# One-hots stored once and read back in the attention passes, node work taken tile by tile

### Which function is being tuned?

```python
def _spline_conv(x, src, dst, u, W, root, b):
    h0, h1 = x @ W[0], x @ W[1]
    msg = (1.0 - u) * h0[src] + u * h1[src]
    agg = segment_sum(msg, dst, n) / jnp.maximum(deg, 1.0)[:, None]
    return agg + x @ root + b
...
for l in range(L):                                   # L = 3, R = 16, H = 4
    ht = jnp.einsum('nd,rdo->nro', h, W_rel[l])
    h_rel = segment_sum(ht[src, etype], dst, n) + h @ W_loop[l] + b_rel[l]
    z = (h @ W_gat[l]).reshape(n, H, DH)
    el, er = jnp.sum(z * attn_l[l], -1), jnp.sum(z * attn_r[l], -1)
    e = leaky_relu(el[src] + er[dst], 0.2)
    ex = jnp.exp(e - segment_max(e, dst, n)[dst])
    alpha = ex / segment_sum(ex, dst, n)[dst]
    h_gat = segment_sum(alpha[:, :, None] * z[src], dst, n).reshape(n, D) + b_gat[l]
    hc = jnp.concatenate([h_rel, h_gat], 1) @ W_fuse + b_fuse
    if l == 0:
        hc = hc * sigmoid(jnp.concatenate([hc, avg], 1) @ W_gate + b_gate)
    h = jax.nn.relu(hc)
```

### What was edited?

The spline pass, which builds the same one-hots, copies them to bfloat16, transposes them, and stores both in a table in DRAM, 256 KB a group. The attention passes load both from it: the transposed ones once the look-ups of the step before have read their buffers, the plain ones once their buffer is free, and ScalarE widens the plain ones to float32. Building, narrowing and transposing are gone from these passes. The look-up for the next step stands ahead of the products of the step's first group instead of at its end. The plan of node work goes by single tiles: denominator, fusion and gate (or output) of one tile all fall in one step, its relation rows in the next.

The diff, cut to its core. In the spline pass (`halve_hot`, `turn_hot` and `store_hot` follow each group):

```diff
         ps = ph.ps("ps", [P, 2, 4, P])
+        halved, hot_turned, hot_kept = ph.sem("halved"), ph.sem("hot_turned"), ph.sem("hot_kept")
+        hot_stored = [ph.sem(f"hot_stored{k}") for k in range(2)]
+        hb = ph.sb("hb", [P, 2, 2, TPG, WIN], BF16)
+        ps_hot = ph.ps("ps_hot", [P, 4 * P])[:, 0:TPG * P // 2].bitcast(BF16).rearrange("p (t e) -> p t e", e=P)
+        e.halved = halved
...
+
+                def turn_hot(g):
+                    pe.wait_ge(halved, g + 1)
+                    if g:
+                        pe.wait_ge(hot_kept, g)
+                    for j in range(TPG):
+                        t = nc.tensor.transpose(ps_hot[:, j, :], hb[:, g % 2, 0, j, :], n.identb[:, :])
+                    t.then_inc(hot_turned, 1)
+
                 for part, order in orders:
                     with part.only(pe):
                         for kind, q in order:
                             if kind == "group":
                                 e.multiply(pe, q)
+                                if q not in (0, NG):
+                                    turn_hot(q - 1)
+                            elif kind == "flush":
+                                turn_hot(q)
...
+
+                def halve_hot(g):
+                    act.wait_ge(e.hot, g + 1)
+                    if g >= 2:
+                        act.wait_ge(hot_stored[g % 2], 16 * (g // 2))
+                    nc.scalar.copy(hb[:, g % 2, 0, :, :], e.oh[:, g % HOTS, :, 0, :]).then_inc(halved, 1)
+
+                def store_hot(g):
+                    act.wait_ge(hot_turned, g + 1)
+                    nc.scalar.copy(hb[:, g % 2, 1, :, :], ps_hot).then_inc(hot_kept, 1)
+                    act.wait_ge(hot_kept, g + 1)
+                    act.wait_ge(halved, g + 1)
+                    act.dma_start(hot_table[g], hb[:, g % 2, :, :, :].rearrange("p a t e -> p (a t e)")).then_inc(hot_stored[g % 2], 16)
+
...
+                                if q not in (0, NG):
+                                    store_hot(q - 1)
+                            elif kind == "flush":
+                                store_hot(q)
+                                for k in range(2):
+                                    act.wait_ge(hot_stored[k], 16 * ((q + 2 - k) // 2))
```

The plan of an attention pass:

```diff
-    chain_of = ["den", "fuse"] + ["gate"] * (l == 0) + ["out"] * (l == LAYERS - 1)
     with_tiles, n_steps = l < LAYERS - 1, NG // RING
...
-
-    tail = drain(splits[n_steps], pending, waiting)
-    redo = drain([], [(kind, q) for q in range(len(CS)) for kind in chain_of], [])
-    return kinds, takes, tiles, splits, tail, redo
-
-
-def attend_layer(nc, n, l, table, er_table, table_next, er_next, flag_table, x_table, w_rel, ht, ht_next, out):
+    closing = {0: ["gate", "late"], LAYERS - 1: ["out", "late"]}.get(l, [])
+    chains, tiles, splits = ([None] * (n_steps + 1) for _ in range(3))
+    t = 0
+    for step in range(1, n_steps):
+        if t < NTABLE and RING * (step - 1) + 1 >= ready_after((t, 1)):
+            chains[step] = (t, 1)
+            if with_tiles:
+                tiles[step + 1], splits[min(step + 2, n_steps)] = t, t
+            t += 1
+    chunks = [(u, 1) for u in range(t)] + ([(t, NTABLE - t)] if t < NTABLE else [])
+
+    def whole(c):
+        return [(kind, c) for kind in ["take", "den", "fuse"] + closing]
+
+    def tiles_of(c):
+        return [(kind, u) for u in range(c[0], c[0] + c[1]) for kind in ("tile", "split")] if with_tiles else []
+
+    tail = []
+    if chains[n_steps - 1] and closing:
+        tail.append(("late", chains[n_steps - 1]))
+    if tiles[n_steps - 1] is not None:
+        tail.append(("split", tiles[n_steps - 1]))
+    if t < NTABLE:
+        tail += whole(chunks[-1])[0:2]
+    if tiles[n_steps] is not None:
+        tail += [("tile", tiles[n_steps]), ("split", tiles[n_steps])]
+    if t < NTABLE:
+        tail += whole(chunks[-1])[2:] + tiles_of(chunks[-1])
+    redo = []
+    for c in CS:
+        redo += whole(c) + tiles_of(c)
+    splits[n_steps] = None
```

Loads, look-up, widening and the order within a step:

```diff
                         sp.dma_start(erw[:, g0 % (2 * RING), :], er_table[bass.ds(base, WIN), :]).then_inc(er_in[g0 % (2 * RING)], 16)
+                        sp.wait_ge(er_done, g0 + RING + 1)
+                        sp.dma_start(oht[:, s, :, :].rearrange("p t e -> p (t e)"), hot_table[g0, :, TPG * WIN:2 * TPG * WIN]).then_inc(oht_in[s], 16)
+                    for s in range(RING):
+                        g0 = st * RING + s
+                        k = g0 % (2 * RING)
+                        sp.wait_ge(used[k], g0 // (2 * RING) + 1)
+                        sp.dma_start(ohb[:, k, :, :].rearrange("p t e -> p (t e)"), hot_table[g0, :, 0:TPG * WIN]).then_inc(ohb_in[k], 16)
 
                 def store(kind, q):
...
-                def turn_hot(i, p, s):
-                    c = 4 * p + s
-                    pe.wait_ge(half_hot, i * 8 + (c + 1))
-                    pe.wait_ge(hot_t, i * 8 + (c + 2))
+                def look_up(i, p):
                     pe.wait_ge(x_ready, i * 2 + (p + 1))
-                    for j in range(TPG):
-                        t = nc.tensor.transpose(ps_t[:, j, :], ohb[:, RING * p + s, j, :], n.identb[:, :])
-                    t.then_inc(hot_turned, 1)
-
-                def look_up(i, p):
-                    pe.wait_ge(hot_t, i * 8 + (4 * p + 6))
-                    pe.wait_ge(scaled, i * 8 + (4 * p + RING))
-                    pe.wait_ge(parted, i * 2 + p)
                     for s in range(RING):
                         pe.wait_ge(er_in[RING * p + s], i * 16 + 16)
+                        pe.wait_ge(oht_in[s], i * 32 + (p * 16 + 16))
                         for j in range(TPG):
                             q = (s * TPG + j) * H * PARTS
                             mm = nc.tensor.matmul(er_ps[:, q:q + H * PARTS], oht[:, s, j, :], erw[:, RING * p + s, :], start=True, stop=True)
                         mm.then_inc(er_done, 1)
 
                 def step(i, p, first, final):
-                    new_tiles = now(tiles, i, p)
+                    new_tiles, chain = now(tiles, i, p), now(chains, i, p)
                     pe.wait_ge(x_ready, i * 2 + (p + 2))
...
+                        node("den", c)
                     if not first:
                         multiply(*before(i, p), 2)
                     pe.wait_ge(grown, i * 2 + (p + 1))
...
-                    for kind, q in now(kinds, i, p):
-                        node(kind, q)
+                    for c in chain:
+                        node("fuse", c)
                     for t in new_tiles:
                         quarter(t, 1)
+                    if not final:
+                        look_up(*after(i, p))
                     multiply(i, p, 0)
                     for t in new_tiles:
                         quarter(t, 2)
-                    if not final:
-                        turn_hot(*after(i, p), 0)
+                    for c in chain:
+                        for kind in closing:
+                            node(kind, c)
                     multiply(i, p, 1)
-                    if not final:
-                        for s in range(1, RING):
-                            turn_hot(*after(i, p), s)
                     for t in new_tiles:
                         quarter(t, 3)
-                    if not final:
-                        look_up(*after(i, p))
                     for t in new_tiles:
...
-                def look_up(i, p, new_tiles):
-                    def keep_turned(s):
-                        c = 4 * p + s
-                        act.wait_ge(hot_turned, i * 8 + (c + 1))
-                        act.wait_ge(er_done, i * 8 + (c + 1 + RING))
-                        nc.scalar.copy(oht[:, s, :, :], ps_t[:, :, :]).then_inc(hot_t, 1)
-
+                def widen(i, p, new_tiles, chain):
                     for s in range(RING):
-                        act.wait_ge(hot[p], i * RING + (s + 1))
-                        nc.scalar.copy(ohb[:, RING * p + s, :, :], oh[:, RING * p + s, :, :]).then_inc(half_hot, 1)
-                        if s:
-                            keep_turned(s - 1)
-                        else:
+                        k = RING * p + s
+                        act.wait_ge(ohb_in[k], i * 16 + 16)
+                        act.wait_ge(used[k], i + 1)
+                        nc.scalar.copy(oh[:, k, :, :], ohb[:, k, :, :]).then_inc(hot[p], 1)
+                        if s == 0:
                             for t in new_tiles:
                                 keep_quarter(t, 2)
-                    keep_turned(RING - 1)
+                            for c in chain:
+                                node("gate", c)
 
...
-                iota = ps_iota.unsqueeze(1).to_broadcast([P, TPG, WIN])
-
-                def build(i, p, s):
-                    k = RING * p + s
-                    dstl = n.c_dstl[:, bass.ds(i * (2 * RING * TPG) + k * TPG, TPG)].unsqueeze(2).to_broadcast([P, TPG, WIN])
-                    dve.wait_ge(used[k], i + 1)
```

(86 more changed lines are left out.)

27 lines of the change are left out of this document (13 added, 14 removed).

### What does the profiler show before the change?

How to read it: one execution, slowest core, us unless ns; L and a number is a source line. 1 busy time by engine, 2 the same in 40 slices (tenths; PEclk the granted TensorE clock), 3 DMA queues, 4 the chain that set the end, 5 groups by cost and what they waited for, 6 DMA issues and landing times. The chain is left out here.

```text
span 4192.4 us, 51351 instructions
## 1 busy us (share of the span) xinstructions
PE 2701.6 (64%) x15601; PEld 2089.4 (50%) x15601; DVE 2290.5 (55%) x5882; ACT 866.1 (21%) x1429; POOL 2783.8 (66%) x2930
## 2 busy tenths in 40 slices
PE   2565555656656666455665578887478877477776
PEld 2555543444434454333442566664366655366665
DVE  4233335444445545223334677874577776477776
ACT  1000010000000110111123234444224444322221
POOL 2777757777767777477773777771577773477773
PEclk8777777787778888667667789999789999778888
DMA  3222211222212222124435446664446664544442
GB/s 99 53 55 58 56 46 51 55 58 56 56 47 58 58 58 63 38 67 128 129 108 201 124 110 194 197 204 192 136 109 187 205 205 170 176 110 111 109 110 64
DMA packets 212183, 451.68 MB, mean 108 GB/s; under 512 B 110466, under 2 KB 130482, under 8 KB 202236
## 3 DMA queue, kind: packets, MB, share of 16 engines
q0 software_dynamic: 113152, 261.74, 24.3%
q10 hardware_dynamic: 14788, 106.26, 6.6%
q1 hardware_dynamic: 83926, 79.92, 5.8%
HBM read 277.80 MB, written 169.90 MB: 107 GB/s over the span
## 5 line engine op out<-in xcount | busy, mean ns | idle before, releaser
L1554 POOL DMA_INDIRECT att_g<-g_table,c_i x1248 | 1203.8, 965 | 690.8 <-issue 368.0
L663 POOL DMA_INDIRECT conv_g<-h_table,c_src x832 | 788.0, 947 | 299.7 <-issue 238.9
L696 PE MATMUL conv_sums<-conv_oh,conv_g 128*128 128x256 f32 x1664 | 569.0, 502 | 405.4 <-DMA conv_g<-h_table,c_src 378.0
L696 PEld LDWEIGHTS conv_sums<-conv_oh,conv_g 128*128 128x128 f32 x1664 | 396.1, 249 | 575.3 <-DMA conv_g<-h_table,c_src 479.4
L1619 PE MATMUL att_ps<-att_oh,att_g 128*128 128x128 f32 x2496 | 606.3, 328 | 63.0 <-DVE acc L1888 46.2
L1620 PE MATMUL att_ps<-att_oh,att_g 128*128 128x128 f32 x2496 | 529.2, 297 | 0.0
L663 POOL DMA_INDIRECT mean_g<-h_table,c_src x416 | 394.9, 949 | 173.8 <-issue 164.0
L1619 PEld LDWEIGHTS att_ps<-att_oh,att_g 128*128 128x128 f32 x2496 | 433.0, 214 | 145.0 <-issue 119.4
L663 POOL DMA_INDIRECT rel_g<-m_table,c_i x416 | 394.0, 947 | 162.8 <-issue 161.0
L1620 PEld LDWEIGHTS att_ps<-att_oh,att_g 128*128 128x128 f32 x2496 | 426.9, 214 | 0.0
L698 PE MATMUL mean_sums<-mean_oh,mean_g 128*128 128x128 f32 x832 | 222.1, 359 | 217.4 <-DMA mean_g<-h_table,c_src 206.9
(11 more groups left out here) (319 smaller groups left out, 4230.3 us busy)
## 6 DMA issues: line engine op xcount, KB each, us to landing
g_table<-att_st ACTq DMA_DIRECT2D x24, 2080.0 KB
g_table<-x ACTq DMA_DIRECT2D x24, 2080.0 KB
g_table<-rel_st SPq DMA_DIRECT2D x12, 2080.0 KB
g_table<-acc SPq DMA_DIRECT2D x12, 2080.0 KB, 8.7
att_g<-g_table,c_i POOLq DMA_INDIRECT x1248, 2.8
conv_g<-h_table,c_src POOLq DMA_INDIRECT x832
mean_g<-h_table,c_src POOLq DMA_INDIRECT x416
rel_g<-m_table,c_i POOLq DMA_INDIRECT x416
```

The costliest lines, as they stand in the source:

```text
L663: pool.indirect_dma_start(self.g[:, b, j, :], None, self.table, bass.IndirectOffsetOnAxis(ap=self.idx[:, t:t + 1], axis=0)).then_inc(part. ...
L696: ins = mm(self.ps[:, s, 0:2 * WIN], self.g[:, b, j, :], self.oh[:, k, j, :, :].rearrange("p a w -> p (a w)"), start=first, stop=last)
L1554: pool.indirect_dma_start(g[:, k, j, :], None, table, bass.IndirectOffsetOnAxis(ap=n.c_i16[:, t:t + 1], axis=0)).then_inc(part.got[k], 16)
```

### How long did it take before?

| | before |
|---|---|
| median of 3 runs | 4191.81 us |
| the profiled execution's own time | 4194.75 us |
| its span | 4192.4 us |
| GpSimd busy | 2783.8 us (66%) |
| TensorE matmuls busy | 2701.6 us (64%) |
| TensorE weight loads busy | 2089.4 us (50%) |
| VectorE busy | 2290.5 us (55%) |
| ScalarE busy | 866.1 us (21%) |
| mean granted clock of TensorE | 0.814 |
| DMA, mean over the span | 108 GB/s |

### What happened to the run time?

The kernel now needs 2.8% more time.

The changed kernel takes 4312.51 us (median of 4 runs, 4306.08 to 4315.39), against 4191.95 us before (median of 4 runs): a ratio of 1.0284, 95% interval 1.0266 to 1.0302. It is 2.8% slower.

What follows compares the result with a forecast made beforehand. The prediction took GpSimd's gathers to bound the three attention passes, with VectorE and TensorE close behind. Its terms, 45 + 63 + 12 + 8 - 5 = 123 us gained, gave 4069 us, range 4010 to 4140.

Steps and rivals of the forecast that it cites:

- The pace of GpSimd: Attention passes: GpSimd sets the pace, 1.26 us a gather, 20.2 us for a step's 16; VectorE and TensorE close behind.
- The steps gain 45 us: Steps of the attention passes: GpSimd wins back 45 of the 60.9 us it waited for TensorE to free buffers.
- The strongest way to slower: Transposed one-hots, loaded after the cut, come 2 us late in 78 steps: 156 us lost, about 4220 us; slower 0.09.
- Traffic as the rival: Attention passes: one-hots by DMA, 1 MB a step, beside stores and gathers already filling 0.57 of the engines; no separate chance.
- The ends of the passes, 83 us: Behind the passes' steps: 63 us from fewer tail tiles, some 12 us of chain, 8 us at the last pass's end.
- 63 + 12: Tails of first and second pass: 5 + 4 fewer tiles at 7 us are 63 us, shorter chains some 12 us.
- The node chains in the steps: Tile-wise node work within the attention steps: the forecast's sum has no cost for it, only gains at the passes' ends.
- The spline pass, 5 us: End of the spline pass: it stores 27 MB and waits for the last store, a cost of 5 us.
- the sum of 123 us: Whole kernel: 45 + 63 + 12 + 8 - 5 = 123 us gained, so 4069 us.

Runs made afterwards that it cites:

- stored one-hots alone: Against the changed kernel, node work goes back to the old plan of chunks; stored one-hots and moved look-up stay: 4372.15 us, ratio 1.0432 to before.

### Why was the prediction wrong?

The main cause of the 120 us by which the kernel became slower: the changed kernel puts the look-up of the next step ahead of the products of the step's first group, in TensorE's program order, while SyncE issues the loads that it needs only after the cut of the same step (the subtraction ahead of the exponential). The eight issues take 7.6 us in the step shown, and over the passes TensorE stood 293.2 us waiting for the one-hots. GpSimd in turn waited 233.3 us for TensorE to free gather buffers instead of 60.9 us, which is the 170 us that the three gather phases lost. Issuing the same loads before the cut, and changing nothing else, took the kernel from 4312.51 to 4103.29 us; putting the look-up back at the end of the step, with the loads left late, took it to 4114.61 us.

**The pace of GpSimd, right.** The forecast held the passes to be close to GpSimd's pace, 1.26 us a gather. With the loads issued early the three phases of 416 gathers took 530, 533 and 529 us, which is about that pace, against 548, 548 and 536 us before.

**The steps gain 45 us, wrong: they lost 170.** This is the step that failed. It took the score sum's wait for the look-up (53.3 us in the stretch that it read, 205.7 us of VectorE's idle time over the passes) as removed by taking the building away and moving the look-up forward, and let GpSimd win back 45 of the 60.9 us that it waited for TensorE. The wait of the look-up itself for its new input stood in the sum at nothing: the loads' start hangs on the cut, and at its new place the look-up comes up before they have landed. With the loads issued early GpSimd's wait fell from 60.9 to 14.5 us, the 45 of the forecast, and the phases gained 39 us (1629.8 to 1591.2 us), so this term was right for a kernel whose loads are early. The move itself wasn't needed: with the look-up back at the step's end the score sum waited 5.1 us.

**The strongest way to slower was named, and underrated.** The forecast had the mechanism as a rival, loads asked for after the cut and needed before the next products, and put 2 us a step and 156 us on it, for 4220 us, with a chance of 0.09 for slower. The look-up's wait was 3.8 us a step (293.2 / 78). Two things were missed. The rival had the loads land late behind the row stores; the greater part is a row of issues: with the score loads ahead of the cut and the one-hots in a single load of the same bytes after it, the kernel took 4161.32 us, 151 of the 209 us back. The Trainium skill, in "DMA: Bandwidth & Descriptors", section "Rules for kernel authors", says to issue a DMA early and to wait on its semaphore late. The trace agrees: the early loads alone cut the wait for the one-hots from 293.2 to 46.7 us.

And the clock was left out. In the step shown TensorE was busy for 2.65 of 6.4 us, and over the 5.9 us of dense products behind that the granted clock was 0.51, the 1.2 GHz level; over the first gather phase it was 0.82 instead of 0.91, and 0.90 with early loads. The same 15185 matmuls were busy 2768.1 us in the changed kernel and 2643.7 us with early loads, 124 us more. How much of that lay on the path was not measured by itself. The Trainium skill describes this in "TensorE: Matmul & The Clock Gate", section "HAM oscillation — how this bites in real kernels": a wait for DMA between bursts of matmuls makes each next burst start slow. The trace agrees in the step shown, with the 0.51 behind the waits for the one-hots.

**Traffic as the rival, refuted.** The early loads move the same bytes at a DMA share of 0.79 over the first phase, above the changed kernel's 0.68, and the phase takes 530 us. Nor is it the late loads of the plain one-hots: ScalarE's widening waited 288.2 us for them in the changed kernel and 286.3 us in the one with the look-up back at the step's end, which took 4114.61 us.

**The ends of the passes, 83 us, mis-sized.** Fewer tiles are left, as forecast: 44 row products instead of 78 around the first pass's end. Gaps and end shrank by 23, 22 and 6 us, 51 in all. The count of tiles was right: behind the last product of the gathered rows the row products fell from 72 to 32 in the first pass and from 64 to 32 in the second, eight to a tile, so nine tiles went. Their price was wrong: this stretch shrank from 81.3 to 53.3 us and from 67.8 to 44.6 us, 51 us for nine tiles and the chains, where the forecast had 63 + 12. Of that, 6 us went again to the slower products between a pass's last gather and that point (29.3 to 34.8 and 28.8 to 29.7 us), and the last pass gave 6 us instead of 8. With early loads gaps and end shrank by 64 us.

**The node chains in the steps were costed at nothing.** The forecast treated tile-wise node work as a rearrangement. With the plan alone, one-hots still built in the passes, the kernel took 4245.45 us: 106 us lost in the steps and 52 us won at the ends. Which part of the chains costs that stays open. The cost doesn't show beside the late loads (stored one-hots alone 4372.15 us, with the plan 4312.51 us), and none shows when the loads are early. In the first pass the gate's function and the exponential now take turns on ScalarE, with 41 loads of their tables of 1.28 us in the gather phase instead of 9; with early loads that phase took 530 us, as did the last pass's with no such load.

**The spline pass, 5 us, doesn't show.** The first gather of the attention passes starts at 2300.8 us, before the change at 2301.3 us. In the four other traces with stores it starts between 2296.6 and 2305.1 us, so a few us either way can't be told.

**The sum as a whole.** With its loads issued early the kernel took 4103.29 us, 89 us less than before and inside the forecast's range of 4010 to 4140; the sum of 123 us is still too high for it, mainly by the ends of the passes.

### What carries over to other kernels?

When an operation is moved earlier in an in-order engine's program, date each of its inputs anew: which wait releases the load's issue, how many issues stand ahead of it in that queue, and when the engine gets there. Loads whose buffers are free need not stand behind a wait that only another load of the same queue needs. The cost of such a stand isn't only its length: the trace's granted clock shows what the products behind it pay.

### What did the runs show of the hardware?

A row of issues held the queue longer than one large load. In the changed kernel a pair of loads (3 KB with its base read into a register first, and 128 KB) took SyncE's queue 1.6 us at its shortest spacing in the step shown (2605.42 to 2606.98 us); the two issues themselves were 0.34 and 0.43 us of it. In the kernel with one load after the cut, the load of 512 KB was issued in 0.4 to 1.9 us.

With early loads, a DMA share of 0.79 and 242 GB/s over the first gather phase left GpSimd's gathers at 1.27 us each (530 us for 416).
